# Block-diagonal scores on array quarters, and k and v turned 128 tokens at a time

## What was changed

- kT and vT hold one column for each token and no zeros, [128, 2, 256]. Silu writes each with one instruction in place of four, and they are no longer cleared at the start.
- A score is four 64x64 products (two pairs of heads, two halves) in place of two 128x128 ones.
- A transpose takes 128 tokens of two heads, so that k and v need 4 each in a block, in one bank use each. The tokens then lie on 128 partitions, and the copies out of PSUM (four of 64x256 each, as before) bring half the chunks to the other half of the partitions.
- Beta is computed with the tokens on 128 partitions, in 4 products in place of 16.
- All four products of v by beta stand where the first two stood; the second v transposes no longer stand after the last projections.

```diff
-        kT = sb("kT", [P, NPAIR, NC, P])
-        vT = sb("vT", [P, NPAIR, NC, P])
+        kT = sb("kT", [P, NPAIR, BT])
+        vT = sb("vT", [P, NPAIR, BT])
...
+        def by_token(use, r, h):
+
+            return psum(use)[halves[r][1]].rearrange("s (p j g d) -> s p j g d", p=NPAIR, j=NJ, g=2)[:, :, :, h, :]
+
+        def by_head(r, h, i):
+
+            return kv[halves[h][1]].rearrange("s p (j r) m d -> s p j r m d", r=2)[:, :, :, r, i, :]
...
-                for c in range(NC):
+                for j in range(NJ):
                     for k in range(DK):
-                        for h, hs in halves:
-                            mm = pe.matmul(psum("bz")[hs, c * NPAIR:(c + 1) * NPAIR], xT1[:, k, c * CT:(c + 1) * CT],
-                                           w_beta[:, k, h * NPAIR:(h + 1) * NPAIR], start=k == 0, stop=k == DK - 1)
+                        mm = pe.matmul(psum("bz")[:, j * HKV:(j + 1) * HKV], xT1[:, k, j * P:(j + 1) * P], w_beta[:, k, :],
+                                       start=k == 0, stop=k == DK - 1)
...
-            def kv_transposes(name, src, p, done, n):
-
-                use = (name, p)
+            def kv_transposes(use, src, done, n):
+
                 pe.wait_ge(*silu.at(n, done))
                 pe.wait_ge(*fill(use, n))
-                for c in range(NC):
-                    mm = pe.transpose(psum(use)[:, c * P:(c + 1) * P], src[:, p, c, :], ident[:])
+                for p in range(NPAIR):
+                    for j in range(NJ):
+                        c = p * NJ + j
+                        mm = pe.transpose(psum(use)[:, c * P:(c + 1) * P], src[:, p, j * P:(j + 1) * P], ident[:])
...
                 for p in range(NPAIR):
-                    mm = pe.matmul(psum(use)[:, p * REP * CT:(p + 1) * REP * CT], kT[:, p, t, :],
-                                   src[:, p * REP:(p + 1) * REP, :], start=True, stop=True)
+                    for _, hs in halves:
+                        mm = pe.matmul(psum(use)[hs, p * REP * CT:(p + 1) * REP * CT], kT[hs, p, t * CT:(t + 1) * CT],
+                                       src[hs, p * REP:(p + 1) * REP, :], start=True, stop=True)
...
-                    dst = (kT, vT)[u]
-                    for _, hs in halves:
-                        for p in range(NPAIR):
-                            ins = act.activation(dst[hs, p, :, hs], y[hs, u % 4, p, :].rearrange("q (c t) -> q c t", c=NC),
-                                                 ACT.Silu)
+                    ins = act.activation((kT, vT)[u][:], y[:, u % 4], ACT.Silu)
...
-            def v_out(p, n):
-
-                use = ("vt", p)
-                dve.wait_ge(*filled(use, n))
+            def v_out(n):
+
+                dve.wait_ge(*filled("vt", n))
                 dve.wait_ge(*beta_done.at(n, 2))
-                for _, hs in halves:
-                    ins = dve.tensor_tensor(kv[hs, p, :, 1, :], psum(use)[hs].rearrange("s (c d) -> s c d", c=NC)[:, :, hs],
-                                            beta[hs, p * NC:(p + 1) * NC].unsqueeze(2).broadcast_to([DH, NC, DH]),
-                                            ALU.mult)
+                for r, rs in halves:
+                    for h in range(2):
+                        gain = beta[rs].rearrange("s (j g p) -> s p j g", j=NJ, g=2)[:, :, :, h]
+                        ins = dve.tensor_tensor(by_head(r, h, 1), by_token("vt", r, h),
+                                                gain.unsqueeze(3).broadcast_to([DH, NPAIR, NJ, DH]), ALU.mult)
...
                 if newest:
-                    v_out(0, n)
+                    v_out(n)
                     k_sums(n)
                 if one_back:
                     head_scales(m)
@@ -1363,8 +1363,6 @@
                     k_norms(n)
                 if two_back:
                     ffn_mix(4, l)
-                if newest:
-                    v_out(1, n)
...
-                for tile in (no_halo, part, g3, kT, vT, Hst, sc3, raw3, last_col, h_last):
+                for tile in (no_halo, part, g3, Hst, sc3, raw3, last_col, h_last):
```

More of the change, by code:

```diff
@@ L54 @@
 BANK_USES = [
-    ["xt1", "bz", ("qkv", 1), ("qkv", 3), ("kt", 1), ("vt", 0), ("qkv", 5), ("gbc", 0), ("mask", 0)],
-    ["gate", ("qkv", 0), ("qkv", 2), ("kt", 0), ("qkv", 4), ("vt", 1), "gcol", ("gbc", 1), ("mask", 1)],
+    ["xt1", "bz", ("qkv", 1), ("qkv", 3), "vt", ("qkv", 5), ("gbc", 0), ("mask", 0)],
+    ["gate", ("qkv", 0), ("qkv", 2), "kt", ("qkv", 4), "gcol", ("gbc", 1), ("mask", 1)],
     [("r", 2), ("v", 2), ("in", 0), ("in", 2), "bu", ("y", 1), ("xt", 4), ("k", 4)],
@@ L146, in hybrid_block_kernel @@
         k_ln = sb("k_ln", [P, NPAIR * NC])
-        beta = sb("beta", [P, NPAIR * NC])
-        beta_e = sb("beta_e", [P, NPAIR * NC])
-        beta_z = sb("beta_z", [P, NPAIR * NC])
+        beta = sb("beta", [P, NJ * HKV])
+        beta_e = sb("beta_e", [P, NJ * HKV])
+        beta_z = sb("beta_z", [P, NJ * HKV])
         az = sb("az", [P, P])
@@ L504, in new_state @@
                 pe.wait_ge(*r_scaled.at(n, t + 1))
-                pe.wait_ge(*drained(("vt", 0), n))
-                pe.wait_ge(*drained(("vt", 1), n))
+                pe.wait_ge(*drained("vt", n))
                 state(0, t, n)
@@ L683, in step @@
                 if newest:
-                    kv_transposes("kt", kT, 0, 1, n)
-                    kv_transposes("kt", kT, 1, 1, n)
+                    kv_transposes("kt", kT, 1, n)
                 if one_back:
@@ L688, in step @@
                 if newest:
-                    kv_transposes("vt", vT, 0, 2, n)
+                    kv_transposes("vt", vT, 2, n)
                 if two_back:
@@ L694, in step @@
                     qkv(5, n)
-                    kv_transposes("vt", vT, 1, 2, n)
                 if one_back:
@@ L819, in log_norms, with k_out @@
                 act.activation(k_ln[:], k_nrm[:], ACT.Ln).then_inc(k_log.sem, 1)
-            def k_out(p, n):
-                use = ("kt", p)
-                act.wait_ge(*filled(use, n))
-                for _, hs in halves:
-                    ins = act.activation(kv[hs, p, :, 0, :], psum(use)[hs].rearrange("s (c d) -> s c d", c=NC)[:, :, hs],
-                                         ACT.Copy)
-                ins.then_inc(free_sem(use), 1)
+            def k_out(n):
+                act.wait_ge(*filled("kt", n))
+                for r in range(2):
+                    for h in range(2):
+                        ins = act.activation(by_head(r, h, 0), by_token("kt", r, h), ACT.Copy)
+                ins.then_inc(free_sem("kt"), 1)
             def exp_spread(g, n):
@@ L947, in step @@
                     silu_out(1, n)
-                    k_out(0, n)
-                    k_out(1, n)
+                    k_out(n)
                 if one_back:
@@ L1041, in gate_args @@
                 dve.wait_ge(*filled("bz", n))
-                dve.tensor_copy(beta_z[:].rearrange("q (p c) -> q p c", p=NPAIR),
-                                psum("bz")[:, 0:NC * NPAIR].rearrange("q (c p) -> q p c", c=NC)).then_inc(free_sem("bz"), 1)
+                dve.tensor_copy(beta_z[:], psum("bz")[:, 0:NJ * HKV]).then_inc(free_sem("bz"), 1)
             def gate_sums(n, q):
@@ L1109, in k_norms @@
                 dve.reciprocal(k_rn[:], k_nrm[:]).then_inc(k_red.sem, 1)
-            def v_out(p, n):
-                use = ("vt", p)
-                dve.wait_ge(*filled(use, n))
+            def v_out(n):
+                dve.wait_ge(*filled("vt", n))
                 dve.wait_ge(*beta_done.at(n, 2))
-                for _, hs in halves:
-                    ins = dve.tensor_tensor(kv[hs, p, :, 1, :], psum(use)[hs].rearrange("s (c d) -> s c d", c=NC)[:, :, hs],
-                                            beta[hs, p * NC:(p + 1) * NC].unsqueeze(2).broadcast_to([DH, NC, DH]),
-                                            ALU.mult)
-                ins.then_inc(free_sem(use), 1)
+                for r, rs in halves:
+                    for h in range(2):
+                        gain = beta[rs].rearrange("s (j g p) -> s p j g", j=NJ, g=2)[:, :, :, h]
+                        ins = dve.tensor_tensor(by_head(r, h, 1), by_token("vt", r, h),
+                                                gain.unsqueeze(3).broadcast_to([DH, NPAIR, NJ, DH]), ALU.mult)
+                ins.then_inc(free_sem("vt"), 1)
             def decay_cols(n):
@@ L1443, in k_squares @@
                 pool.wait_ge(*drained(("S3", NC - 1), n - 1))
+                pool.wait_ge(*drained("kt", n))
                 for p in range(NPAIR):
-                    pool.wait_ge(*drained(("kt", p), n))
                     pool.tensor_tensor(M[:, p, :].rearrange("s (c d) -> s c d", c=NC), kv[:, p, :, 0, :], kv[:, p, :, 0, :],
```

## The program it belongs to

```python
qkv = jnp.concatenate([x @ Wq, x @ Wk, x @ Wv], axis=-1)      # 16 q heads, 4 k and v heads of 64
qkv = jax.nn.silu(causal_conv(qkv, Wconv))
beta = jax.nn.sigmoid(x @ Wb)                                 # one per token and k/v head
v = v * beta[..., None]
k = k / (jnp.linalg.norm(k, axis=-1, keepdims=True) + EPS)
q = q * HK ** (-0.5)
k, v = jnp.repeat(k, 4, axis=2), jnp.repeat(v, 4, axis=2)
def step(carry, inp):
    Hkk, Hkv = carry
    qt, kt, vt, gt = inp
    d = jnp.exp(gt)[..., None, None]
    Hkk = d * Hkk + kt[..., :, None] * kt[..., None, :]
    Hkv = d * Hkv + kt[..., :, None] * vt[..., None, :]
    xq = qt
    for _ in range(2):
        xq = qt - 0.25 * jnp.einsum('bhk,bhkl->bhl', xq, Hkk)
    return (Hkk, Hkv), jnp.einsum('bhk,bhkv->bhv', xq, Hkv)
```

## Baseline

| | before |
|---|---|
| median of 3 runs | 954.95 us (953.83 to 962.83) |
| profiled execution, its own time | 950.11 us |
| its span, slowest core | 948.3 us (cores 937.9 to 948.3) |
| busy: TensorE / its weight loads | 805.7 us (85%) / 653.9 us (69%) |
| busy: VectorE / ScalarE / GpSimd | 689.5 (73%) / 384.1 (41%) / 355.5 us (37%) |
| chain that ended last, by engine | TensorE 52%, VectorE 31%, ScalarE 10%, issue 4% |
| granted TensorE clock, by core | 0.919 to 0.938 |

### Profiler output for the unedited kernel

How to read it: one execution, slowest core, us unless ns; L and a number is a source line. 1 busy time by engine, 2 the same in 40 slices (tenths; PEclk the granted TensorE clock), 3 DMA queues, 4 the chain that set the end, 5 groups by cost and what they waited for, 6 DMA issues and landing times.

```text
span 948.3 us, 19329 instructions; the slowest of 8 cores (937.9 to 948.3 us)
## 1 busy us (share of the span) xinstructions
PE 805.7 (85%) x7792; PEld 653.9 (69%) x7792; DVE 689.5 (73%) x1421; ACT 384.1 (41%) x835; POOL 355.5 (37%) x313
## 2 busy tenths in 40 slices
PE   3679789898998899988998899997998889997573
PEld 3557667776787777766787777876877777776352
DVE  6667686798759886798869886798777985665233
ACT  3733741528243461427343461427425381312121
POOL 3164344342534335433544334433452435441111
PEclk9779979999899989998899989998899998998687
DMA  8200000000000000000000000000000000000000
GB/s 236 65 1 2 2 12 2 1 1 1 24 2 1 2 12 12 2 2 1 24 1 2 1 12 13 1 1 2 23 2 1 1 1 12 2 1 1 11 1 11
DMA packets 9655, 12.00 MB, mean 13 GB/s; under 512 B 2144, under 2 KB 7776, under 8 KB 9312
## 3 DMA queue, kind: packets, MB, share of 16 engines
q1 hardware_dynamic: 9568, 10.77, 3.8%
HBM read 8.67 MB, written 2.10 MB: 11 GB/s over the span
## 4 chain that ended last, share of the span: by engine, by line
PE 52%; DVE 31%; ACT 10%; issue 4%; POOL 1%; DVEq 1%; DMA 0%; POOLq 0%; ACTq 0%
PE bank L430 7%; DVE y L1062 7%; PE bank L442 6%; PE bank L527 6%; PE bank L447 5%; DVE mixed L1062 4%; PE bank L538 4%; PE bank L460 3%; PE bank L549 3%; PE bank L560 3%; PE bank L384 3%; DVE mixed L1198 2%; PE bank L413 2%; PE bank L350 2%; DVE part L1078 2%
## 5 line engine op out<-in xcount | busy, mean ns | idle before, releaser
L1062 DVE SCALAR_TENSOR_TENSOR y<-raw,w_conv,y 128x256 f32<-128x256 f32 x288 | 142.1, 561 | 2.4 <-ACT y L796 2.3
L442 PE MATMUL bank<-Pb,kv 64*64 64x256 f32 x768 | 108.8, 405 | 5.8 <-issue 1.9
L1145 DVE TENSOR_TENSOR Pb<-bank,M 128x512 f32<-128x512 f32 x96 | 65.7, 684 | 49.8 <-PE bank L430 47.4
L1471 POOL TENSOR_TENSOR x2E<-x,expG 128x512 f32<-128x512 f32 x32 | 44.4, 1386 | 137.5 <-DVE x L1152 137.5
L1505 POOL TENSOR_TENSOR Hst<-Hst,expG 128x1024 f32<-128x1024 f32 x32 | 64.6, 2020 | 69.4 <-PE bank L447 69.3
L430 PE MATMUL bank<-x,kT 128*128 128x256 f32 x256 | 75.3, 419 | 15.3 <-DVE x L1152 15.3
L442 PEld LDWEIGHTS bank<-Pb,kv 64*64 64x64 f32 x768 | 48.5, 139 | 47.7 <-issue 23.9
L1062 DVE SCALAR_TENSOR_TENSOR mixed<-raw,conv_w,mixed 128x256 f32<-128x256 f32 x96 | 50.4, 593 | 41.7 <-ACT mixed L887 41.7
L859 ACT ACTIVATE xfT<-bank 128x512 f32<-128x512 f32 x24 | 14.3, 595 | 158.2 <-PE bank L350 158.1
L1471 POOL TENSOR_TENSOR qE<-qT,expG 128x512 f32<-128x512 f32 x32 | 42.3, 1323 | 83.3 <-ACT qT L813 83.3
L1433 POOL TENSOR_TENSOR ln_rs<-ln_ve,half_neg 128x2 f32<-128x2 f32 x40 | 28.8, 719 | 109.9 <-DVE ln_ve L1024 109.5
(11 more groups left out here) (176 smaller groups left out, 1870.7 us busy)
## 6 DMA issues: line engine op xcount, KB each, us to landing
xin<-in_x SPq DMA_DIRECT2D x8, 256.0 KB, 2.8
out_x<-xres SPq DMA_DIRECT2D x8, 256.0 KB, 2.2
w_o<-in_w_o SPq DMA_DIRECT2D x1, 1024.0 KB, 8.5
w_in<-in_w_in SPq DMA_DIRECT2D x1, 1024.0 KB, 8.7
expG<-in_w_qkv SPq DMA_DIRECT2D x3, 256.0 KB, 5.3
oT<-in_w_qkv SPq DMA_DIRECT2D x3, 256.0 KB, 5.9
w_out<-in_w_out SPq DMA_DIRECT2D x1, 512.0 KB, 8.3
M<-in_head_rows SPq DMA_DIRECT2D x1, 384.0 KB, 7.0
```

The costliest lines, as they stand in the source:

```text
L442: mm = pe.matmul(psum(use)[hs, p * REP * CT:(p + 1) * REP * CT], kv[hs, p, t, m, :], Pb[hs, Pi, p * REP:(p + 1) * REP, :], start=p == 0, s ...
L1062: dve.scalar_tensor_tensor(acc[:, e, :], src[:, first + e, i:i + BT], weights[:, tile + e, i:i + 1], acc[:, e, :], ALU.mult, ALU.add).then ...
L1145: dve.tensor_tensor(Pb[:, i], psum(use)[:].rearrange("s (i t) -> s i t", i=NT), M[:, :, t * CT:(t + 1) * CT], ALU.mult).then_inc(free_sem( ...
L1471: return pool.tensor_tensor(dst[:], src, expG[:, :, t * CT:(t + 1) * CT], ALU.mult)
```

## A guess before measuring

TensorE with its weight loads was taken to bound the kernel; 0.2 - 0.4 - 0.4 - 0.7 + 0.8 = -0.5 us a block, -4 us over 8, perhaps 1 or 2 us more from slack: 949 us, range 936 to 961.

## On the chip

Run time went up by 0.6%.

| | before | after |
|---|---|---|
| median of 4 runs each | 954.42 us (953.83 to 962.83) | 960.0 us (959.8 to 971.36) |
| profiled execution, its own time | 950.11 us | 960.04 us |
| its span, slowest core | 948.3 us | 958.2 us |
| spans of the 8 cores | 937.9 to 948.3 us | 953.9 to 958.2 us |
| granted clock, by core | 0.919 to 0.938 | 0.906 to 0.911 |

The ratio is 1.006, 95% interval 1.003 to 1.0089: 0.6% slower. The median after lies inside the predicted range, the direction was missed. On a second occasion the kernel before took 944.3 us and the changed one 944.37 us, ratio 1.0009 (0.9974 to 1.0044). Both numbers have to be explained: why there is no gain, and why the first comparison shows a loss. Ratios leave out executions in which some cores were granted a markedly lower clock than others; medians are of all.

The account below looks back on a forecast made before the run.

Parts of the forecast that it names:

- The products of v: All four products of v by beta (0.422 us each) stand ahead of key sums and head scales, where two stood: +0.8 us a block.
- Transposes: Turning k and v: sixteen transposes become eight, 4.9 us busy saved for k, about as much for v; a third counted, -0.4 us a block.
- Beta: Beta's 0.88 us a block of 32 records becomes 8 records with wider loads; half taken, -0.4 us a block.
- Silu: Four pieces of 0.407 us become one of 0.622 us; only v's is on the chain, -0.7 us a block taken.
- Scores: Quarter scores meet full products: 0.14 us more where the form changes, two scores gain it, one loses it: about +0.2 us a block.
- Slack elsewhere: Perhaps 1 or 2 us more gained from slack, beyond the -4 us over the 8 blocks; no place named.
- strongest way to the other side: Quarter scores cost 0.14 us more at 96 scores (+13 us), v products delay head scales (+7 us), savings off the chain: 970 us.

## Afterwards

### Why the prediction was wrong

The forecast was 949 us, a gain of 0.5 us in each of the 8 blocks and 1 or 2 us elsewhere; measured were 960.0 against 954.42 us, a loss of 0.6%, and on a second occasion 944.37 against 944.3 us, no difference. The main cause is that the steady blocks became longer instead of shorter, by three parts that the sum had too low or not at all: the scores in quarters, the products of v ahead of the head scales, and TensorE's clock. On core 3, between profiles without a stretch at 0.81, the way to the first output projection is 5.6 us shorter and the seven intervals between the output projections are 11.2 us longer, 1.6 us each on average. With the scores alone in quarters the intervals grow by 4.0 us; with v and beta alone rearranged, so that all four products of v by beta run on VectorE ahead of the head scales, by 4.2 us, and TensorE's wait for the head scales grows from 13.0 to 23.8 us (23.2 us with the whole change). The other 3.0 us were not run by themselves. About half of the 11.2 us, 5.9 us, is a lower clock of TensorE, by an estimate from windows of 2 us. With two of the four products of v left out altogether the kernel took 935.0 us against 944.0 of before, and the intervals fell by 10.2 us.

The extra loss in the first comparison goes with a third level of the granted clock: 0.81 between 130 and 215 and again between 240 and 285 us, where the same kernel on the second occasion had 0.96 to 1.00. In these two blocks core 0 lost 14.4 us to the kernel before.

Point by point:

- *The products of v, +0.8 us a block, with TensorE's clock left as it was.* This step failed. The two products more are 0.86 us on the chain, as forecast. But TensorE's idle time before the head scales grew by 10.2 us over 7 blocks, 1.5 us in each, 0.6 us of it since the four transposes of v that ran in the old wait are gone. And the forecast had no term for the clock, which cost an estimated 5.9 us over the seven intervals. With the two products left out, the median core's time fell by 14.8 us, of which 6 us are the products and 8.7 us, by the same estimate, the clock. How a wait here leads to low clock there is not shown: in one block followed in both kernels, low clock as long as before stands behind the wait, and another stretch of it had moved from a score to the head means and transposes, 1.1 us more on the chain.
- *Transposes, -0.4 us a block.* This step failed too: no saving is found on the chain. They became fewer (k's went from 9.7 to 5.8 us busy), but four of v's, 0.60 us at full clock, lead to VectorE's first product of v as before, and four of k's, 0.60 us, now lie on the chain ahead of k's copies.
- *Beta, -0.4 us a block.* Wrong: 0.98 us for 8 records, after 0.88 us for 32. The mean weight load became 208 to 216 ns where it had been 149 ns, with 128 columns in place of 64; the count of instructions was no measure here.
- *Silu, -0.7 us a block.* Right in place and sign. From the end of the last score to the first copy of k one block took 4.20 us in place of 5.32 us, and the silu of v had left the chain: 1.1 us.
- *Scores, +0.2 us a block.* Right in kind, too small. A score of quarters between full products costs 0.15 us itself and 0.19 us in the product behind it, and the forecast counted only the first. With the scores changed alone, typical cores took 938.6 us against 935.9 us at an equal clock, 2.7 us or 0.3 us a block.
- *Slack elsewhere, 1 or 2 us.* More than that at the start: the first output projection began at 121.1 us instead of 126.7 us. With the old amount of clearing put back it began at 122.8 us, so 1.7 us are the clears that the forecast had not priced. With v and beta alone it began at 122.9 us.

That the time of the slowest core is still equal on the second occasion has to do with the spread: the cores of before lie mostly between 928 and 943 us, those of the changed kernel between 937 and 943 us. It is no sign that the forecast's gain was nearly there. The forecast's strongest way to the other side named the right terms, the change of form of the scores and the products holding the head scales back, and priced them at 13 and 7 us. On 955 us they add up to 975 us, not to the 970 us that it gave.

What stays open: whether the change makes low clocks likelier where they occur at all. On the first occasion both kernels had the level of 0.81. Core 0 of before had it in pieces of 12 to 14 us in seven blocks, core 0 of after for 90 us and 54 us in the first two and then no more, and the times of each kernel lay close together there (three of four within 1.2 us), so the 0.6% may belong to that occasion. None of the ten later executions of the changed kernel fell below a mean clock of 0.93 on any core, while the kernel before, compared with itself, came out at 1.014 by low clocks. On the other hand no core of before, in the 44 executions listed by core, nor of the scores alone, in 10, had a mean clock below 0.89, and six executions of the kernels with the changed v and beta had some, of 33. They were spread over several occasions, and no experiment was made to tell chance from cause.

On that stretch, the Trainium skill, page "TensorE: Matmul & The Clock Gate", section "Seeing it yourself", describes a peak-current limiter that takes a whole die to 13/16 of its clock (81.2%) when three of its cores run dense matmuls, and holds it while the load lasts. The level agrees with the 0.81 of the windows and it was in all 8 cores; that it lasts with the load does not: at 343 to 433 us the same cores had 0.96 to 0.98 in later blocks of the same work, and on the other occasion they had 0.96 to 1.00 in the same windows.

The page "TensorEngine Tiling (Array Packing)" of the Trainium skill, section "Key Properties", says that a change of the tiling mode drains TensorE. The trace fits it: quarters behind a full product take 1.01 us and behind quarters 0.86, and a full product behind quarters 1.92 us in place of 1.73.

### What to carry to other kernels

When work is taken off one engine and moved together on another, find the wait in which the two meet and ask what it will be afterwards: four transposes fewer ahead of a wait lengthened it here by their 0.6 us and saved nothing. Leave a term for TensorE's clock, as wide as the saving: here it gave up 5.9 us more. Run each part of a change alone: two parts of this one lengthened the blocks by 4 us each, and only one of them won anything at the start. Count products by what they load and by the form of their neighbours, not by their number; a form that fits one call costs at both of its edges. On 8 cores, compare the kernel before with itself before reading half a per cent, and read the granted clock of every core beside every time.

### What the runs showed of the hardware that was not expected

- A third level of the granted clock, 0.81, for 85 us on end, in every core of one profile, in pieces of 12 to 14 us in the other kernel's profile of that occasion, and absent from both programs' profiles on other occasions. The kernel before against itself came out at a ratio of 1.014, with mean clocks down to 0.906 on some cores.
- Taking out 6 us of VectorE work ahead of one wait shortened the median core by 14.8 us (940.2 to 925.4 us), about two and a half times the work, while its mean granted clock rose from 0.936 to 0.948; by an estimate from windows of 2 us, 8.7 us of this are the clock.
- Eight records of 128x4 with weight loads of 128 columns take longer (0.98 us) than thirty-two of 128x2 with loads of 64 columns (0.88 us).
- A score in quarters between full products costs 0.15 us itself and 0.19 us more in the full product behind it.
